# Reading every fortieth gather of a graph kernel row by row from SyncE and ScalarE

**Profile.** One profiled execution on the slowest core, in us unless ns is written; L12 is line 12 of the kernel. 1 busy time (PEld: TensorE's weight loads), 2 busy tenths in 40 slices (PEclk: granted clock), 3 DMA queues, 4 the chain that ended last, 5 costly groups with the idle time before them and its releaser, 6 DMA issues. The chain is left out here.

```text
span 2794.5 us, 21449 instructions
## 1 busy us (share of the span) xinstructions
PE 911.4 (33%) x5706; PEld 456.3 (16%) x5706; DVE 1050.0 (38%) x1751; ACT 564.9 (20%) x554; POOL 1737.2 (62%) x1672
## 2 busy tenths in 40 slices
PE   4232222222223222222222222222222210387776
PEld 3010000000001000000000000000000000376662
DVE  3142222122212222222122222222122349798887
ACT  1000000000000000000000000000000049789984
POOL 4656666666666666766676666666667631486663
PEclk7665555555555555555555555555555555699999
DMA  7463444344434443444444434456554459897842
GB/s 201 99 171 97 110 118 109 86 119 125 107 87 117 122 117 83 116 116 107 109 119 118 105 96 114 125 147 192 146 158 123 114 169 385 309 317 246 267 124 100
DMA packets 247380, 404.59 MB, mean 145 GB/s; under 512 B 66782, under 2 KB 132124, under 8 KB 234736
## 3 DMA queue, kind: packets, MB, share of 16 engines
q1 hardware_dynamic: 141417, 290.49, 34.4%
q0 software_dynamic: 50048, 51.30, 10.6%
q10 hardware_dynamic: 55819, 61.63, 6.7%
HBM read 295.52 MB, written 107.76 MB: 144 GB/s over the span
## 5 line engine op out<-in xcount | busy, mean ns | idle before, releaser
L394 POOL DMA_INDIRECT rows<-p_table,idx x1500 | 1415.0, 943 | 737.7 <-issue 466.5
L441 PE MATMUL z_ps<-into_z,with_w 128*64 128x512 f32 (+1 forms) x784 | 380.8, 1069 | 752.3 <-issue 459.3
L546 ACT ACTIVATE z_sb<-z_ps 128x512 f32<-128x512 f32 x196 | 116.6, 596 | 2035.3 <-remote 1147.8
L711 DVE TENSOR_TENSOR z_sb<-z_sb,xg_ps 128x512 f32<-128x512 f32 x144 | 98.5, 684 | 715.5 <-remote 445.0
L488 PE MATMUL xg_ps<-ident,rows 128*128 128x128 f32 x564 | 156.2, 432 | 628.7 <-DMA rows<-p_table,idx 484.6
L680 DVE TENSOR_TENSOR into_z<-d_in,node_ps 84x1024 f32<-84x1024 f32 x196 | 235.3, 1201 | 157.1 <-issue 80.3
L1003 POOL TENSOR_TENSOR h_buf<-h_buf,s_all 128x1536 f32<-128x1536 f32 x66 | 224.2, 3417 | 84.0 <-ACT h_buf L971 83.8
L606 DVE COPY idx<-src_idx 128x16 int32 (+1 forms) x93 | 16.6, 179 | 681.6 <-remote 424.8
L488 PEld LDWEIGHTS xg_ps<-ident,rows 128*128 128x128 f32 x564 | 100.2, 215 | 862.5 <-DMA rows<-p_table,idx 646.7
L441 PEld LDWEIGHTS z_ps<-into_z,with_w 128*64 128x64 f32 x784 | 58.7, 204 | 824.7 <-issue 664.1
L713 DVE BATCH_NORM_STATS2 stats<-z_sb 128x512 f32 (+1 forms) x196 | 135.7, 692 | 69.6 <-ACT z_sb L546 26.6
(11 more groups left out here) (156 smaller groups left out, 752.9 us busy)
## 6 DMA issues: line engine op xcount, KB each, us to landing
s_all<-edge_mem SPq DMA_DIRECT2D x102, 768.0 KB, 7.1
d_in<-dst_f SPq DMA_DIRECT2D x97, 672.0 KB
edge_mem<-z_sb ACTq DMA_DIRECT2D x97, 512.0 KB
into_z<-e_main SPq DMA_DIRECT2D x98, 336.0 KB
near<-near_mem SPq DMA_DIRECT2D x65, 504.0 KB, 5.2
near_mem<-near_one SPq DMA_DIRECT2D x97, 336.0 KB
rows<-p_table,idx POOLq DMA_INDIRECT x1500
agg<-edge_mem SPq DMA_DIRECT2D x8, 768.0 KB
```

What stands on the lines that cost most here:

```text
L394: gp.indirect_dma_start(out=to[0:size.tile, t, h, :], out_offset=None, in_=table, in_offset=bass.IndirectOffsetOnAxis(ap=which, axis=0)).t ...
L441: mm = pe.matmul(to[h * F:(h + 1) * F, 0:w], which(h)[0:height], into_z[s][0:height, h, 0:w], start=first, stop=last)
L546: act.activation(z_sb[s][:, 0:size.half], z_ps[s % 2][:, 0:size.half], ACT.Copy).then_inc(e_copied, 1)
L711: v.tensor_tensor(z, z, xg_ps[s][:, part], ALU.add).then_inc(z_copied, 1)
```

**Old kernel.**

| what | before |
|---|---|
| median of three runs | 2804.51 us |
| the profiled execution: time, span | 2796.36 us, 2794.5 us |
| busy: GpSimd, VectorE, TensorE, ScalarE | 62%, 38%, 33%, 20% |
| GpSimd's gathers with `idx` (L394) | x1500, 943 ns each, first at 112.1 us, last at 2263.5 us |
| DMA queues: software, SyncE's (q1), ScalarE's (q10) | 10.6%, 34.4%, 6.7% of 16 engines' span |

**Task.**

```python
total_edge = concatenate([x[src], x[dst], edge_feats], axis=-1)
nbr_filter = sigmoid(bn(total_edge @ W1.T + b1, g1, bt1))
nbr_core   = softplus(bn(nbr_filter, g2, bt2))
agg        = segment_sum(nbr_filter * nbr_core, dst, num_segments=12500)
out        = layernorm(x + (x + bn(agg, g3, bt3)))
```

**Patch.** In every fifth group from the tenth on (g = 9, 14, ..., 194: 38 groups), the last 128 rows of the second half are no longer gathered by GpSimd. SyncE and ScalarE read 64 of them each, one `dma_start` of 256 bytes a row, with the row's number loaded from a list in SBUF into a register, 32 numbers at a time. The rows go to four buffers of their own, `hand`, which also take the fourth tile of the group's first half from GpSimd; TensorE turns that tile from `hand` and waits for its 128 row transfers by a semaphore of each buffer. The row reads are spread evenly over the groups before the one that needs them: SyncE issues about 25.6 a pair, up to 14 of them behind the load of `dst` and the others behind the loads of the pair; ScalarE issues 12.8 a group, behind its copy, load and store. GpSimd's loop is now over 20 groups, since 20 is a multiple of both four buffers and five groups. In the branch for widely spread `dst`, SyncE's and TensorE's loops change to match.

```diff
+HAND_GROUPS = 5
+HAND_UNITS = GROUPS // HAND_GROUPS
+HAND_BUFS = 4
+HAND_STRETCH = 32
...
+def hand_unit(g):
+
+    u = g // HAND_GROUPS
+    return u if u > 0 and g % HAND_GROUPS == HAND_GROUPS - 1 else None
...
+            hand_list = sb("hand_list", [HAND_UNITS, P], I32)
+            hand = [sb(f"hand{u}", [P, 2, F]) for u in range(HAND_BUFS)]
+            hand_in = [sem(f"hand_in{u}") for u in range(HAND_BUFS)]
+            ROWS_OF_UNIT = P // 2
+            HAND_ROWS = (HAND_UNITS - 1) * ROWS_OF_UNIT
...
+            def hand_row(eng, which, low, k, values):
+
+                u, r = 1 + k // ROWS_OF_UNIT, k % ROWS_OF_UNIT
+                if r % HAND_STRETCH == 0:
+                    at = low + r
+                    _, values = nc.values_load_multi_w_load_instructions(
+                        hand_list[u:u + 1, at:at + HAND_STRETCH], engines=[which], min_val=0, max_val=N_PAD - 1,
+                        skip_runtime_bounds_check_because="the ends of the edges are numbers of nodes, as for the indirect reads")
+                    if u > HAND_BUFS:
+                        eng.wait_ge(z_ready, (u - HAND_BUFS) * HAND_GROUPS + HAND_GROUPS)
+                eng.dma_start(hand[u % HAND_BUFS][low + r:low + r + 1, 1, :],
+                              p_table[bass.ds(values[r % HAND_STRETCH], 1), :]).then_inc(hand_in[u % HAND_BUFS], 16)
+                return values
+
...
+                def hands_until(j):
+
+                    return min(HAND_ROWS, max(0, (j - 2) * 2 * ROWS_OF_UNIT // HAND_GROUPS))
+
+                def rows_by_hand(k, end, values):
+                    for row in range(k, end):
+                        values = hand_row(sp, mybir.EngineType.SP, 0, row, values)
+                    return values
+
+                def load(j, s, bases, general, values):
+                    if FETCH_AT <= j and 2 * (j - FETCH_AT) < EARLY + C_SLOTS:
                         fetch_ahead(2 * (j - FETCH_AT))
                         fetch_ahead(2 * (j - FETCH_AT) + 1)
                     spread_dst(j)
-                    if not isinstance(j, int) or j >= 2:
+                    values = rows_by_hand(hands_until(j), min(hands_until(j) + 14, hands_until(j + 1)), values)
+                    if j >= 2:
                         store_near(j - 2, s)
                         sp.wait_ge(e_copied, j * 2 - 2)
...
+                    return rows_by_hand(min(hands_until(j) + 14, hands_until(j + 1)), hands_until(j + 1), values)
...
-                def gather(j, g, s, size, table):
+                def gather(j, g, s, size, table, unit=None):
 
                     first = isinstance(g, int) and g < 2 * S
...
-                    to, done = (rows_ahead[s], ahead[s]) if is_ahead(g) else (rows[s], gathered[s])
+                    done = ahead[s] if is_ahead(g) else gathered[s]
                     for t in range(size.tiles):
                         for h in range(2):
                             place = h * size.tiles + t
+                            by_hand = unit is not None and t == TILES - 1
+                            if by_hand and h == 1:
+                                continue
                             which = src_idx[:, g, place:place + 1] if first else idx[s][0:size.tile, place:place + 1]
-                            gp.indirect_dma_start(out=to[0:size.tile, t, h, :], out_offset=None, in_=table,
+                            to = hand[unit % HAND_BUFS][:, 0, :] if by_hand else (rows_ahead[s] if is_ahead(g) else rows[s])[0:size.tile, t, h, :]
+                            gp.indirect_dma_start(out=to, out_offset=None, in_=table,
                                                   in_offset=bass.IndirectOffsetOnAxis(ap=which, axis=0)).then_inc(done, 16)
...
-                for g in range(S, 3 * S):
-                    gather(g // 2, g, g % S, FULL, p_table)
-                with gp.Fori(3, R_TURN) as i:
-                    for s in range(S):
-                        gather(i * 2 + s // 2, i * S + s, s, FULL, p_table)
-                for g in range(R_TURN * S, GROUPS):
-                    gather(g // 2, g, g % S, FULL, p_table)
+                for g in range(S, CYCLE):
+                    gather(g // 2, g, g % S, FULL, p_table, hand_unit(g))
+                with gp.Fori(1, GROUPS // CYCLE) as i:
+                    for k in range(CYCLE):
+                        gather(i * (CYCLE // 2) + k // 2, i * CYCLE + k, k % S, FULL, p_table, hand_unit(k + CYCLE))
+                for g in range(GROUPS // CYCLE * CYCLE, GROUPS):
+                    gather(g // 2, g, g % S, FULL, p_table, hand_unit(g))
...
+                        pe.wait_ge(gathered[s], landed)
+                    if unit is not None:
+                        pe.wait_ge(hand_in[unit % HAND_BUFS], unit_turn * P * 16)
 
                     def edges(t):
+                        if unit is not None and t == TILES - 1:
+                            return hand[unit % HAND_BUFS][:].rearrange("p h f -> p (h f)")
                         return (rows_ahead if is_ahead(g) else rows)[s][0:size.tile, t, :, :].rearrange("p h f -> p (h f)")
...
+                def units_until(g, s):
+
+                    return sum(1 for u in range(1, HAND_UNITS) if u % S == s and u * HAND_GROUPS + HAND_GROUPS - 1 <= g)
+
+                def landed_until(turn, g, size):
+
+                    lists = turn - (0 if g < S else 1)
+                    return (lists * 2 * TILES + 2 * size.tiles - units_until(g, g % S)) * 16
+
+                def one(g, size, general):
+                    unit = hand_unit(g) if size is FULL else None
+                    loads = 0 if unit is None else sum(1 for u in range(1, unit + 1) if u % HAND_BUFS == unit % HAND_BUFS)
+                    group(g, g % S, g // S, size, general, landed_until(g // S, g, size), unit, loads)
+
...
+                def hands_until(g):
+
+                    return min(HAND_ROWS, max(0, (g - 2) * ROWS_OF_UNIT // HAND_GROUPS))
+
+                def rows_by_hand(g, values):
+                    for row in range(hands_until(g), hands_until(g + 1)):
+                        values = hand_row(act, mybir.EngineType.Activation, ROWS_OF_UNIT, row, values)
+                    return values
+
+                def four(i, values):
...
+                        values = rows_by_hand(g, values)
+                    return values
...
+        "src_h": src_t[:, HAND_GROUPS - 1::HAND_GROUPS, 1, TILES - 1].T,
```

More of the change, by code:

```diff
@@ L108, in pipeline, with build @@
         step(t, t % slots, t // slots)
-def build(nc, xt, x_nodes, src_t, src_r, dst_t, dst_r, dst_h, dst_hr, e_main,
+def hand_unit(g):
+    u = g // HAND_GROUPS
+    return u if u > 0 and g % HAND_GROUPS == HAND_GROUPS - 1 else None
+def build(nc, xt, x_nodes, src_t, src_r, src_h, dst_t, dst_r, dst_h, dst_hr, e_main,
           x, w_dst, w_src, w_edges, norms, out):
@@ L238, in build @@
             src_in, dst_in, w_in, w_in2 = sem("src_in"), sem("dst_in"), sem("w_in"), sem("w_in2")
+            hands_listed = sem("hands_listed")
             x_loaded = [sem(f"x_loaded{n}") for n in range(BLOCKS)]
@@ L258, in build @@
             R_SLOT, R_TURN = GROUPS % S, GROUPS // S
+            CYCLE = S * HAND_GROUPS
             FETCH_AT = (GROUPS // S * S - 32) // 2
@@ L273, in _ @@
                 sp.dma_start(src_idx[:], src_t).then_inc(src_in, 16)
+                sp.dma_start(hand_list[:], src_h).then_inc(hands_listed, 16)
                 sp.dma_start(dst_hi, dst_h).then_inc(dst_in, 16)
@@ L327, in four_bases @@
                     return bases
-                def load(j, s, bases, general):
-                    if isinstance(j, int) and FETCH_AT <= j and 2 * (j - FETCH_AT) < EARLY + C_SLOTS:
+                def hands_until(j):
[6 more added lines that the diff above has]
+                    if FETCH_AT <= j and 2 * (j - FETCH_AT) < EARLY + C_SLOTS:
                         fetch_ahead(2 * (j - FETCH_AT))
@@ L343, in load @@
                     if general:
[L344 to L347, removed]
+                        with sp.Fori(0, 2 * WINDOWS) as w:
+                            sp.wait_ge(win_used, j * 2 * WINDOWS + w + 1)
+                            sp.dma_start(qw_in[:], q_table[bass.ds(w % WINDOWS * WIN, WIN), :]).then_inc(win_loaded, 16)
+                    return rows_by_hand(min(hands_until(j) + 14, hands_until(j + 1)), hands_until(j + 1), values)
                 def all_groups(general):
[L350 to L362, removed]
+                    bases, values = None, None
+                    for j in range(PAIRS_OF):
+                        if j % 2 == 0 and not general:
+                            bases = four_bases(j // 2)
+                        values = load(j, j % 2, bases, general, values)
                     store_near(PAIRS_OF - 2, PAIRS_OF % 2)
@@ L371, in _ @@
                 sp.wait_ge(q_stored, 16 * BLOCKS)
+                sp.wait_ge(p_stored, 16 * BLOCKS)
+                sp.wait_ge(hands_listed, 16)
                 sp.wait_ge(flag_set, 1)
```

(33 more changed lines are left out.)

**After the run.** Change in run time: +28.3%.

The changed kernel takes 3601.1 us (median of ten runs, 3557.1 to 3615.39) against 2801.4 us before: a ratio of 1.283, with an interval of 1.278 to 1.288. It is about 800 us slower, where 2762 us had been forecast.

What follows compares the result with a forecast made beforehand. The prediction took issue and landing of GpSimd's software gathers to bound the kernel together. Savings of 47 to 54 us, less some 5 us for small transfers sharing the DMA engines, led to 2762 us, range 2738 to 2835.

Steps and rivals of the forecast that it cites:

- the price of an issue: SyncE's rows: 0.26 us each to issue, as ScalarE's 76-row load, so 6.7 us a pair against 9.3 us waiting.
- case for slower: SyncE: a row costs 0.4 us, 10.2 us a pair; edge-feature and destination loads late, about 2900 us; slower 0.29.
- ScalarE's idle time: ScalarE: 12.8 rows a group take 3.3 us of the group's 11.4 us, with far more than that idle.
- The gain that was forecast: GpSimd: 38 fewer gathers save 47 us if only issue shrinks, 54 us if the landing wait shrinks in proportion.
- the landing of the gathers: GpSimd and TensorE, 70 to 2265 us: landing limits together with issue; TensorE waits 567.8 us for rows.
- The 5 us that the prediction allowed: DMA engines: 4864 small transfers share them at the same bytes, charged some 5 us as an unmeasured allowance.

**Why the prediction was wrong.**

**The main cause: small transfers issued in a row by SyncE and ScalarE, and the register instructions that go with them, are held while GpSimd's gathers run.** With the rows kept and the gathers left out from the ninth group on, the same row took 0.43 us on SyncE and the kernel 2152 us; with the gathers beside them a row took 3.57 us in long runs of gathers, 1.01 us on average, and the kernel 3601 us against 2801 us before the change. With the 4864 row transfers replaced by 76 of 64 rows it took 2731 us, faster than before.

**The step that failed is the price of an issue.** The prediction took 0.26 us for the issue of a row, from ScalarE's loads of 76 rows in the trace before, and got 6.7 us a pair of groups on SyncE against 9.3 us of idle time. Measured, 25.6 rows at 1.01 us are 25.9 us. Even where no gathers run a row is 0.42 us, since two register instructions go with it (a row by one instruction took 0.27 us); that alone would have been 10.8 us a pair, over the idle time.

**ScalarE's loads were the wrong row to read the price from.** They come one a group, behind a copy, and in the trace before all 196 took 261 to 528 ns. SyncE's two loads of the same kind and size stand right behind two other transfers, and there the hold was to be seen. The views of SyncE's line and of ScalarE's line in the kernel before (ns: shortest, median, longest):

```profile
L342 SPq MOVE with_w<-q_table x196: 3/29/1394, 73.0 to 2240.8; - x196
L342 SPq DMA_DIRECT2D with_w<-q_table x196: 4/546/1394, 73.1 to 2242.2; - x196
```

```profile
L560 ACTq MOVE with_w<-q_table x196: 29/29/38, 71.5 to 2227.7; - x196
L560 ACTq DMA_DIRECT2D with_w<-q_table x196: 261/262/528, 71.6 to 2227.8; - x196
```

A register move took up to 1394 ns on SyncE, and none over 38 ns on ScalarE. One pair of SyncE's loads that the prediction quoted took 5.59 us, 2.8 us each. That is near the price of a held row; the prediction put it down to the queue, named it only in its case for slower, and charged 0.4 us a row there.

**That ScalarE's idle time would take its rows did not hold either.** The prediction had them at 3.3 us of the 11.4 us of a group. With only ScalarE's rows read one by one the kernel took 3165 us: the copy of the product stands behind the rows, and TensorE and VectorE wait for it, VectorE for 1249.8 us from 400 to 2900 us.

**The case for slower that the prediction named had the side and a part of the mechanism, and not the size.** It made SyncE's loads of the edge features and of `dst` late, as happened, but with 0.4 us a row, the price without any gathers, and came to about 2900 us. The rest, as the timeline of the changed kernel shows it, is a loop: late loads stop TensorE, so the indices come late and the gathers stop; the rows then go through, the gathers start again and the rows are held again. GpSimd's wait for indices rose by 857 us, 809 us net of the gathers taken away.

**The gain that was forecast was there.** With the 38 gathers fewer and the rows in two transfers a unit of 128 rows the kernel won 69 us where 47 to 54 us had been counted. What gave the further 15 to 22 us was not tried. The prediction also let the landing of the gathers limit the kernel before. That has little support: over all its gathers, from the instruction's start to the end of its last data packet, the median is 2.2 us, and nine in ten land within some 4.6 us. The 5 us that the prediction allowed for small transfers that share the DMA engines were measured by no run of their own.

**What a page says of it.** The Trainium skill, "DMA: Bandwidth & Descriptors", section "Issuing engines are not separate DMA queues", says that DMAs started by the scalar, sync or gpsimd engine run on the same 16 engines, so that several issuing engines only save the time of the issue, usually small beside the transfer itself. In this trace the issue was what was lost: 2432 rows at 1.01 us on SyncE. The Trainium skill, "Perfetto Trace Analysis", section "DMA Instruction — HWDGE (DVE, Sync)", says that the profiled time of such an instruction spans the wait for the shared descriptor generator, its use and the excess semaphore increments. SyncE's times of 228 ns that grow to 1427 ns agree with a wait for something shared. The register moves of up to 1461 ns, which issue no transfer, show that more than this wait is in it; and with the gathers left out, from 116 us on, SyncE's transfers still took up to 1122 ns, while no register move took more than 38 ns.

**What stays open** is which resource the gathers and the two engines share: leaving the gathers out takes away both their start on GpSimd and their traffic. Every timed execution on record was also traced for its span and its granted clock, so no run shows either whether the hold is as long where nothing is recorded. The runs show when the hold is there and what it costs, not where in the chip it arises.

**What to carry to other kernels.**

Work moved from one engine's instruction to many small transfers is priced by the issue, counted with its register instructions, and read from a place in the trace where several stand in a row beside the load that will run there; a lone transfer of another engine shows the price of a free queue. If SyncE or ScalarE show register moves of hundreds of nanoseconds while gathers run, expect rows by hand to be held too: here they cost 2.2 to 3.6 us each in long runs of gathers. And a queue that also loads what the next group needs should take on few transfers, not many: 76 transfers in place of 4864 turned a loss of 800 us into a gain of 69 us here, though for neighbouring rows, which the edges do not offer.

**What the runs showed of the hardware that was not expected.**

- Register moves and arithmetic on SyncE and ScalarE, 29 and 37 ns, took up to 1461 and 1407 ns while gathers ran; in such stretches instructions started mostly 0.70 us apart, or twice that, on both engines. With the gathers left out from the ninth group on, all of ScalarE's took 29 and 37 ns, and SyncE's at most 38 and 42 ns once the first gathers were over.
- The hold is not there from the first instruction. In one stretch of the changed kernel gathers began at 1010.8 us and the rows became slow at about 1021 us; it ended at 1054.4 us, 5 us after the last gather of the run at 1049.3 us. Over the 66 runs of gathers in which a row's register instruction took over 100 ns, the first such came 3.8 us after the run's begin in the median (0.3 to 22.4 us, and rows are not under way at all times), so the 10 us are no fixed delay; the last ended 3.0 us behind the run in the median and 5.3 us at most. Lone loads of ScalarE, one a group, took at most 528 ns in the kernel before.
- A row on SyncE in long runs of gathers cost 3.57 us with three instructions and 1.21 us with one.
